# Moving the third last group's last network behind the experts, with step tables of their own for the first and last iterations

**Profile.** One profiled execution on the slowest core, in us unless ns is written; L12 is line 12 of the kernel. 1 busy time (PEld: TensorE's weight loads), 2 busy tenths in 40 slices (PEclk: granted clock), 3 DMA queues, 4 the chain that ended last, 5 costly groups with the idle time before them and its releaser, 6 DMA issues.

```text
span 458.6 us, 12258 instructions
## 1 busy us (share of the span) xinstructions
PE 426.1 (93%) x4876; PEld 364.2 (79%) x4876; DVE 356.2 (78%) x887; ACT 311.2 (68%) x589; POOL 57.3 (12%) x100
## 2 busy tenths in 40 slices
PE   5579999999999999999999999999999999887396
PEld 3369888888989897989888798989798888783285
DVE  5756958987988888987898798887897778548652
ACT  3476648784987759693978578784969398723551
POOL 4002003000310032001400041002300130000012
PEclk9779999999999999999999999999999999998699
DMA  3960000000000000100000000000000000000000
GB/s 109 325 170 25 1 1 1 25 1 1 2 25 13 3 0 0 34 0 0 0 23 11 0 0 23 11 0 2 2 12 3 1 1 1 14 3 0 0 1 23
DMA packets 15361, 10.00 MB, mean 22 GB/s; under 512 B 1078, under 2 KB 13920, under 8 KB 15328
## 3 DMA queue, kind: packets, MB, share of 16 engines
q1 hardware_dynamic: 15328, 9.53, 7.1%
HBM read 8.48 MB, written 1.05 MB: 21 GB/s over the span
## 4 chain that ended last, share of the span: by engine, by line
PE 84%; DVE 7%; ACT 2%; SPq 2%; DMA 2%; issue 2%; POOL 1%; ACTq 0%; POOLq 0%; DVEq 0%
PE pair L598 24%; PE hid L527 7%; PE hid L528 6%; PE hid L529 6%; PE at L708 4%; PE mix L748 3%; PE at L742 3%; PE at L797 3%; PE mix L570 2%; PE mix L809 2%; PE pair L534 2%; PE ra L641 2%; DMA w<-in_L_ffn_w 2%; PE ra L653 2%; PE ra L662 2%
## 5 line engine op out<-in xcount | busy, mean ns | idle before, releaser
L853 ACT ACTIVATE hT<-hid,vecs 128x256 f32<-128x256 f32 x256 | 103.3, 474 | 56.8 <-PE hid L529 55.2
L598 PE MATMUL pair<-w,hT 128*64 128x128 f32 x2048 | 125.1, 275 | 1.2 <-ACT hT L853 1.2
L598 PEld LDWEIGHTS pair<-w,hT 128*64 128x64 f32 x2048 | 110.6, 137 | 18.6 <-issue 14.7
L527 PE MATMUL hid<-slotsT_hi,w_hi 128*128 128x256 f32 x256 | 80.9, 316 | 2.3 <-DVE slotsT_lo L1139 2.3
L528 PE MATMUL hid<-slotsT_lo,w_hi 128*128 128x256 f32 x256 | 72.2, 282 | 0.0
L529 PE MATMUL hid<-slotsT_hi,w_lo 128*128 128x256 f32 x256 | 72.2, 282 | 0.0
L527 PEld LDWEIGHTS hid<-slotsT_hi,w_hi 128*128 128x128 f32 x256 | 48.6, 190 | 11.6 <-issue 10.0
L528 PEld LDWEIGHTS hid<-slotsT_lo,w_hi 128*128 128x128 f32 x256 | 48.8, 190 | 0.3
L529 PEld LDWEIGHTS hid<-slotsT_hi,w_lo 128*128 128x128 f32 x256 | 48.5, 189 | 0.0
L497 POOL TENSOR_TENSOR f_pow<-f_pow_in,power 128x4 f32<-128x4 f32 x8 | 8.1, 1017 | 261.5 <-DVE f_pow_in L1254 261.5
L1065 DVE TENSOR_TENSOR eo<-pair,b_all 128x512 f32<-128x512 f32 x32 | 21.9, 685 | 16.5 <-PE pair L598 16.5
(11 more groups left out here) (235 smaller groups left out, 852.3 us busy)
## 6 DMA issues: line engine op xcount, KB each, us to landing
exps<-in_L_ffn_w SPq DMA_DIRECT2D x4, 512.0 KB, 6.8
w<-in_L_ffn_w SPq DMA_DIRECT2D x4, 512.0 KB, 7.8
ctx_in<-in_ctx SPq DMA_DIRECT2D x8, 128.0 KB, 2.2
x_in<-in_x SPq DMA_DIRECT2D x8, 128.0 KB, 2.2
out<-res SPq DMA_DIRECT2D x8, 128.0 KB, 1.9
KM<-in_L_ffn_fc_q SPq DMA_DIRECT2D x2, 256.0 KB, 4.1
KM<-in_L_ffn_fc_scales SPq DMA_DIRECT2D x2, 256.0 KB, 4.9
Dm<-in_L_ffn_slot_embeds SPq DMA_DIRECT2D x1, 256.0 KB, 2.9
```

Of the source, the lines that this page charges most:

```text
L527: pe.matmul(out, lhsT[0], rhs[0], start=True, stop=False)
L598: ins = pe.matmul(pair[64 * k:64 * k + 64, 128 * b:128 * b + 128], hT[:, p, k, c, 64 * b:64 * b + 64], w2[:, 2 * p + k, c, :], start=(c == ...
L853: ins = act.activation(hT[:, e // 2, e % 2, c, :], hid[half][:, TOK * (c % 2):TOK * (c % 2) + TOK], ACT.Gelu, bias=vecs[:, C_B1 + HC * e + ...
```

**Old kernel.**

| | before |
|---|---|
| time, median of 3 | 460.47 us |
| the profiled execution's own time | 460.53 us |
| its span | 458.6 us |
| TensorE busy / VectorE / ScalarE / GpSimd | 93% / 78% / 68% / 12% |
| last chain: TensorE / VectorE / ScalarE / GpSimd | 84% / 7% / 2% / 1% |
| first product of an expert, in the chain | 27.05 us |
| span's end less the end of the last experts' output product (about 408 us) | about 50 us |

**Reference program.**

```python
x = x + r(layernorm(x), ctx)          # r: decayed running sum of ctx*ctx, times the query
# soft mixture of 8 experts with 64 slots each
logits = xn @ sn.T                    # 64 tokens x 512 slots
dispatch, combine = softmax(logits, over tokens), softmax(logits, over slots)
slots = dispatch.T @ xn
x = x + combine @ (gelu(slots @ w1 + b1) @ w2 + b2)
# cross attention, 16 heads of 8, with a learned temperature for each row and head
s = Q @ K.T / sqrt(8)
t = exp(clip(mlp(mean(s), mean(max(s)), var(softmax(s)))))
x = x + softmax(Q @ K.T / (2 * t)) @ V @ Wo.T + bo
# last network, 128 -> 512 -> 128
x = x + 0.5 * (silu(layernorm(x) @ fc1 + fb1) @ fc2 + fb2)
```

**Modification.** One piece more of the work counts as "ended": the third last group's `feed` (group 5) uses the experts' PSUM banks, and its steps may be placed beyond the last piece of iteration 7, from where they are carried into iteration 8. Iterations 0 and 7 get tables of their own, and all tables have new numbers. In the last group the sums of squares are folded in half on GpSimd, each chunk of the last network has its own bank and its own semaphore count, and the output goes out in two halves. `keep_clock` calls are added and taken away. In the first routing the maxima, exponentials and copies stand in another order. The power of the last network is asked for in two halves, in every group.

```diff
+ENDED = 3
 STEPS_AT = {
-    "pe": {"attend": (0, 2, 4, 5, 10, 13, 20, 21, 22, 25, 27, 27, 29, 31, 32), "feed": (5, 8, 19), "turn": (2,),
-           "route": (4, 14, 14, 19, 22, 27, 28, 28), ...
-           "last_attend": (0, 2, 9, 9, 9, 9, 9, 9, 15, 15, 21, 21, 21, 32, 32), "last_feed": (18, 30, 32)},
+    "pe": {"attend": (0, 3, 5, 6, 10, 13, 21, 22, 23, 25, 27, 27, 29, 31, 32), "feed": (5, 8, 13), "turn": (2,),
+           "route": (5, 5, 13, 19, 23, 27, 28, 28), ...
+           "last_attend": (0, 5, 9, 9, 17, 17, 19, 24, 28, 31, 32, 32, 32, 32, 32), "last_feed": (19, 30, 32),
+           "late_attend": (0, 1, 3, 4, 5, 10, 21, 21, 22, 26, 27, 27, 28, 31, 32), "late_feed": (31, 34, 52),
+           "late_turn": (3,), "early_turn": (0,), "early_route": (5, 5, 13, 21, 21, 27, 28, 32)},
...
+            "late_feed": (11, 30, 47), ...        # dve
+            "late_feed": (33, 38), ...            # act
...
-def iteration(unit, it, experts, stages, steps_first):
-    running, table = [], STEPS_AT[unit]
+def iteration(unit, it, experts, stages, steps_first, carried=()):
+    running, table = list(carried), STEPS_AT[unit]
...
+            elif isinstance(it, int) and it == GROUPS - 1:
+                at = "late_" + name
+            elif isinstance(it, int) and it == 0:
+                at = "early_" + name
...
+    return [(stage, tuple(n - PIECES - 1 for n in at if n > PIECES)) for stage, at in running if at[-1] > PIECES]
...
-            return isinstance(g, int) and g >= GROUPS - 2
+            return isinstance(g, int) and g >= GROUPS - ENDED
...
+        def chunk_bank(g, c):
+            if last(g):
+                return (hid[0][:, :], hid[1][:, :], ra[0], ra[1])[c][:, 0:TOK]
+            return feed_banks(g)[c // 2][:, TOK * (c % 2):TOK * (c % 2) + TOK]
+        last_z = [pair[:, 0:128], mix[:, 0:128]]
...
             # gpsimd, attend
+                if last(g):
+                    for j in range(T):
+                        pool.wait_ge(s["e2_ready"], nth(g, T, j + 1))
+                        folded = slice(0, H if j == 0 else H // 2)
+                        pool.tensor_tensor(e2[:, j, folded, 0:S // 2], e2[:, j, folded, 0:S // 2], e2[:, j, folded, S // 2:S], ALU.add).then_inc(s["e2_folded"], 1)
+                yield
...
-                pool.wait_ge(s["f_pow_asked"], nth(g, 1, 1))
-                pool.tensor_tensor(f_pow[:, :], f_pow_in[:, :], power[:, :], ALU.pow).then_inc(s["f_pow_ready"], 1)
+                for k in range(T):
+                    half = slice(T, 2 * T) if k == 0 else slice(0, T)
+                    pool.wait_ge(s["f_pow_asked"], nth(g, T, k + 1))
+                    pool.tensor_tensor(f_pow[:, half], f_pow_in[:, half], power[:, half], ALU.pow).then_inc(s["f_pow_ready"], 1)
...
             # tensor, route: the first group
+                    if not before(g):
+                        keep_clock((4, 2)[q], hid[0])      # ahead of DT_ready
+                        if not before(g):
+                            keep_clock(1, hid[0])          # ahead of D_dve
+                    if j == 1 and not before(g):
+                        keep_clock(4, pair)                # behind the slot products
...
             # tensor, attend: the last group
+                    keep_clock(3, pair)                    # ahead of y2_ready
+                    keep_clock(1, pair)                    # ahead of y2T_ready
-                        keep_clock(2, pair)
+                        keep_clock(1, pair)
                     keep_clock(6, pair)
+                    pe.wait_ge(s["Dm1_ready"], nth(g, 1, 1))
+                    keep_clock(4, pair)
+                    pe.wait_ge(s["e2_ready"], nth(g, T, 2))
+                    keep_clock(4, pair)
                 pe.wait_ge(s["mean_ready"], nth(g, 1, 1))
...
             # tensor, feed
                 if last(g):
-                    keep_clock(6, pair)
+                    keep_clock(2, pair)
...
+                if last(g):
+                    for c in range(HC):
+                        pe.wait_ge(s["last_u_ready"], c + 1)
+                        for j in range(T):
+                            ins = pe.matmul(last_z[j], uT[:, c, 128 * j:128 * j + 128], fc2[:, c, :], start=(c == 0), stop=(c == HC - 1))
+                            if j == 0 and c == HC - 1:
+                                ins.then_inc(s["z_up"], 1)
...
             # scalar, route
+                row_weights(0)
+                yield
+                if before(g):
+                    row_weights(1)
+                else:
+                    second_weights()
+                yield
+                if before(g):
+                    second_weights()
+                else:
+                    row_weights(1)
...
             # vector, attend: the sums of squares
-                    ins = dve.tensor_reduce(s2[:, j, :], e2[:, j, :, :], AX, ALU.add)
+                    if last(g):
+                        if j == T - 1:
+                            dve.tensor_reduce(s2[:, j, H // 2:H], e2[:, j, H // 2:H, :], AX, ALU.add)
+                        folded = slice(0, H if j == 0 else H // 2)
+                        dve.wait_ge(s["e2_folded"], j + 1)
+                        ins = dve.tensor_reduce(s2[:, j, folded], e2[:, j, folded, 0:S // 2], AX, ALU.add)
+                    else:
+                        ins = dve.tensor_reduce(s2[:, j, :], e2[:, j, :, :], AX, ALU.add)
```

More of the change, by code:

```diff
@@ L90 @@
-    "sp": {"feed": (13,), "route": (10,), "first_route": (7,), "last_feed": (32,)},
+    "pe": {"attend": (0, 3, 5, 6, 10, 13, 21, 22, 23, 25, 27, 27, 29, 31, 32), "feed": (5, 8, 13), "turn": (2,),
+           "route": (5, 5, 13, 19, 23, 27, 28, 28), "later_consts": (4, 24), "first_route": (1, 17, 17, 25, 25, 25, 25, 30),
+           "first_consts": (1, 6), "last_attend": (0, 5, 9, 9, 17, 17, 19, 24, 28, 31, 32, 32, 32, 32, 32),
+           "last_feed": (19, 30, 32), "late_attend": (0, 1, 3, 4, 5, 10, 21, 21, 22, 26, 27, 27, 28, 31, 32),
+           "late_feed": (31, 34, 52), "late_turn": (3,), "early_turn": (0,), "early_route": (5, 5, 13, 21, 21, 27, 28, 32)},
@@ new lines @@
+    "dve": {"attend": (0, 0, 0, 4, 5, 10, 10, 14, 15, 16, 20, 20, 22, 25, 26, 30, 32), "feed": (0, 3, 19), "turn": (0,),
+            "route": (0, 4, 6, 7, 10, 15, 19, 19, 20, 20, 23, 24, 24, 28, 30), "later_consts": (17, 21),
+            "split_later": (1, 12), "first_route": (0, 4, 4, 6, 21, 26, 26, 28, 28, 28, 29, 29, 30, 31, 31),
+            "first_consts": (6, 6, 21), "split_first": (30, 31),
+            "last_attend": (0, 3, 3, 3, 3, 7, 7, 7, 7, 7, 22, 30, 30, 30, 30, 30, 30), "last_feed": (0, 18, 30),
+            "late_attend": (0, 0, 0, 2, 2, 2, 8, 12, 13, 15, 19, 19, 25, 25, 25, 30, 32), "late_feed": (11, 30, 47),
+            "late_turn": (29,), "early_turn": (0,), "early_route": (0, 0, 1, 3, 7, 18, 22, 24, 24, 24, 24, 24, 24, 30, 32)},
@@ new lines @@
+    "act": {"attend": (2, 3, 5, 11, 12, 19, 20, 20, 22, 22, 24, 30, 32), "feed": (7, 7), "turn": (2,),
+            "route": (0, 7, 11, 20, 21, 22, 24, 26, 30, 30), "later_consts": (7, 17), "split_later": (4, 8),
+            "first_route": (9, 22, 22, 27, 29, 31, 32, 32, 32, 32), "first_consts": (13, 13), "split_first": (30, 30),
+            "last_attend": (0, 0, 1, 6, 6, 9, 9, 11, 11, 12, 15, 24, 31), "last_feed": (29, 30),
+            "late_attend": (0, 2, 2, 9, 9, 19, 20, 22, 22, 22, 22, 25, 32), "late_feed": (33, 38), "late_turn": (18,),
+            "early_turn": (1,), "early_route": (2, 18, 18, 22, 22, 22, 24, 26, 28, 30)},
@@ new lines @@
+    "pool": {"attend": (10, 10, 28, 28), "feed": (16,), "turn": (9, 20), "route": (11, 25), "later_consts": (7, 31),
+             "first_route": (1, 14), "first_consts": (10,), "last_attend": (2, 2, 20, 22), "last_feed": (2,),
+             "late_attend": (6, 8, 23, 32), "late_feed": (20,), "late_turn": (26, 27), "early_turn": (17, 17),
+             "early_route": (16, 22)},
+    "sp": {"feed": (5,), "route": (5,), "first_route": (32,), "last_feed": (4,), "late_feed": (34,), "early_route": (32,)},
@@ L135, in all_iterations @@
         iteration(unit, it, experts, stages, steps_first)
+    carried = ()
     for it in range(GROUPS - 2, GROUPS + 2):
-        iteration(unit, it, experts, stages, steps_first)
+        carried = iteration(unit, it, experts, stages, steps_first, carried)
 def build(nc, a, out):
@@ L319, in build @@
             slots_up slots_hi_ready slots_lo_ready r_pow_asked r_pow_ready route_step
[L320 removed]
+            CT_up CT_dve CT_act rC_ready x1b_ready kept_ready h_up h_ready e2_folded res0_ready last_u_up last_u_ready b2_in eo_up eo_ready out_up x2_ready
             V_set V_up V_ready K_up KT_ready KM_ready x2b_ready y2_ready y2T_up y2T_ready Q_up QT_ready mean_ready
@@ L407, in feed @@
             def feed(g):
-                sp.wait_ge(s["res_ready"], nth(g, 1, 2))
-                sp.dma_start(group(out_groups, g), res[:, :, :]).then_inc(s["out_done"], 16)
+                if last(g):
```

(99 more changed lines are left out.)

14 lines of the change are left out of this document (removed).

**After the run.** Faster: a run takes 3.7% less time than it did.

The changed kernel takes 443.71 us (median of 4 runs, 442.08 to 444.59) against 460.56 us: a ratio of 0.963, with a 95% interval from 0.9598 to 0.9662. The profiled execution took 444.42 us, its span is 442.3 us against 458.6 us.

The account below looks back on a forecast made before the run. TensorE was taken to set the pace in steady iterations, short chains through VectorE, ScalarE and GpSimd at both ends. Terms of 4.1, 4.7 and 1.5 us, less 0.7, gave a 9.6 us gain: 450.9 us, range 447.0 to 455.0.

Parts of the forecast that it names:

- The moved network, "I take 4.1 us off": Iteration 7: moving the third last group's last network out takes its first and second products away, a gain of 4.1 us.
- They should fit there, behind the scores.: Tail: the moved network's products, 2.0 and 2.1 us, fit a 10 us stretch where TensorE is busy for 3.79.
- The tail, 4.7 us: Tail: earlier small products 1.2 us, folded squares 1.0, last network's earlier start 0.8 and covered second products 1.7; 4.7 us.
- The start, 1.5 us: First routing: one row exponential ahead of the weights' copy, and slot products at about half of 2.10 us; about 1.5 us.
- I give back 0.7 us: Loss of 0.7 us: GpSimd's power in two instructions ahead of the last attention's, and new loop places as likely to cost.
- The rival, about 462 us: Moved activations delay ScalarE's key copy, VectorE queues, tail lengthens, loop loses 1 us in five iterations; slower by over 0.2%: 0.04.

**Why the prediction missed: the right direction, and little more than half of the gain.**

Forecast were 450.9 us, a gain of 9.6 us, and a range down to 447.0 us. Measured were 443.71 us. The main cause of the outcome is iteration 7: 46.9 us became 40.9 us, the largest of five parts, and it takes two things together, the third last group's last network moved behind the experts and step places for iteration 7 alone that close the gaps left. With the network put back at the places that the loop uses the kernel took 449.29 us, with it moved but the loop's places kept 446.71 us, with both 443.71 us; with the own places and the network back 456.84 us.

The step that failed most is the one on the step places. The forecast took the loop's new places as no gain and had no term for the places of their own that iterations 0 and 7 got. Put back one at a time, they were worth 3.7 us in iteration 7, 1.2 us in iteration 0 and 1.6 us in the loop: 6.5 us together, near the 6.7 us by which the sum of the spans' gains exceeds the forecast. What else was off nearly cancels: the move was worth 1.9 us of iteration 7 for 4.1, iteration 0 won a further 1.5 us and the start 2.1 us for 1.5. In detail:

- **The moved network, "I take 4.1 us off".** The mechanism was right, the step that failed is the term's size. Iteration 7 lost 6.0 us, 3.3 us of busy time and 2.7 us of idle time. The kernel before had 3.28 us of TensorE's idle time in this iteration (46.9 us long, 43.62 us busy), and the forecast counted the work taken out and left the idle time alone, though the iteration was called one "that TensorE fills". By the runs the move by itself is worth 1.9 us of iteration 7, less than forecast: at the loop's places an expert's product then waits 1.8 us for its activation, which stands in ScalarE's queue behind the attention's exponentials and a table load, and the network's second products (2.05 us) had covered that wait. The iteration's own places are worth another 3.7 us. The 0.4 us left lie between the kernel before and the changed one with the network back at the loop's places, and no run isolates them. The own places close gaps, and they work only with the network gone: with it back among them the scores waited 3.9 us for its activations.
- **"They should fit there, behind the scores."** Right that they fit. The tail with the network is 40.9 us long and without it 41.3 us, both at full clock. Only the second products stand behind the scores, where TensorE had waited 6.9 us for the variance; the first stand ahead of the last group's key product. They are the smaller part of what fills the wait: behind the second products, 2.05 us, come 6.42 us of clock passes.
- **The tail, 4.7 us.** In the profiled execution 3.6 us were won (46.7 us became 43.1 us). In the three runs that left the tail as it was and changed only step places elsewhere (in iteration 7, in iteration 0 or in the loop) the tail was 40.8 to 40.9 us long, at least 5.8 us less than before; there the clock stayed full, while in the changed kernel's profile it fell to 0.50 between 428 and 432 us. The tail of 43.1 us came once more, at the same clock of 0.92, with the start's clock passes left out. The forecast's 4.7 us lies between. Of its parts, the four reductions shortened from 4.5 us to 3.8 us (1.0 us was forecast), and the stretch from the last network's scaled input to its result from 6.03 to 4.58 us (1.45 us, for 1.7 us). The clock passes ahead of the last network took 1.38 us for 2.59 us (0.8 us was forecast for them). None of these parts was put back by itself, so what each is worth in the length of the tail is read from the chain and not shown by a run.
- **The start, 1.5 us, by one row exponential less ahead of the copy and slot products at half their time.** Both reasons held, and the size was a little low: the first expert product came 2.1 us earlier. By the order, the slot products of the first half wait only for VectorE's copy; without the added clock passes, at the same half clock as before, they started at 19.48 us for 21.30 us. By the clock, they took 1.13 us for 2.13 us, and from VectorE's first maximum to the first expert product it took 11.97 us with the passes and 12.97 us without. In the changed kernel's own profile this 1.0 us hardly shows, since the experts' weights landed at 18.56 us there and the chain went through them: the first expert product came only 0.2 us later without the passes, in an execution in which they landed 0.7 us earlier. The order was changed in no run by itself.
- **Iteration 0 had no term.** It became 2.7 us shorter. Its own places are worth 1.2 us of it, 0.87 us of them because the transposes of C moved ahead of the first expert product. The rest fits the products that ran at half clock before (1.5 us).
- **"I give back 0.7 us", since new places "are as likely to cost as to win".** This step failed too. Iterations 1 to 6 won 1.9 us, and with the loop's old places put back they took 1.6 us more. The forecast gave no row for its view of them. The power in two instructions does cost more GpSimd time (702 ns twice for 1017 ns once), but in the changed kernel's profile neither half is on the chain that ended last. In four runs whose tail kept the full clock the last network's two halves are on it with 1.39 us, so a small cost is real there.
- **The rival, about 462 us.** It did not come: the key copy on ScalarE began at 402.02 us, right at the end of its product, so no activation of the moved network stood in its way, and the loop became shorter by 1.9 us and not longer by 5.

In one sum: forecast 4.1 + 4.7 + 1.5 - 0.7 = 9.6 us; found 6.0 + 3.6 + 2.1 + 2.7 + 1.9 = 16.3 us. Of the 6.7 us that were missed, 2.7 us are iteration 0, 2.6 us the loop, 1.9 us iteration 7 and 0.6 us the start, less the 1.1 us that the tail fell short.

**What to carry to other kernels.**

When work leaves an iteration of a saturated engine, price it by the iteration's length, not by the work: read its idle time as well, since a chain through the other engines may keep the length (here 3.4 us of work was worth 1.9 us), and a new order of the rest may take the gaps away on top (another 3.7 us). Iterations that differ from the loop, the first and the last, deserve places of their own in each engine's queue, and they must be tried together with what was moved. Before clock passes at a start are judged by two profiles, it has to be seen which arrival the chain goes through in each: here most of 1.0 us of gain was hidden by weights that landed 0.7 us later.

**What the runs showed of the hardware.**

TensorE's granted clock fell in the tail of the changed kernel although the engine was busy for most of the time. The two rows at the fall:

```profile
424.00:428.00 4.00, 3.11 (x75) 2.84 (x73) 2.82 (x8) 3.53 (x6) 0.00 (x0) 0.97 0.01 4
428.00:432.00 4.00, 3.53 (x16) 3.12 (x17) 1.39 (x8) 0.90 (x3) 0.19 (x1) 0.50 0.00 0
```

The clock of 0.50 is the lower of the two levels, 1.2 GHz. With iteration 7 at the loop's places, the same tail kept 1.00 through 3.50 and 3.08 busy us of 4:

```profile
428.00:432.00 4.00, 3.50 (x78) 3.23 (x76) 2.52 (x7) 3.01 (x5) 0.00 (x0) 1.00 0.00 0
432.00:436.00 4.00, 3.08 (x24) 2.82 (x25) 1.69 (x11) 1.30 (x4) 0.38 (x1) 1.00 0.00 0
```

It is worth about 2.2 us (tails of 43.1 and 40.9 us). Of the changed kernel's own four runs, the two with a mean clock of 1.00 took 442.08 and 442.99 us, those with 0.992 and 0.996 took 444.42 and 444.59 us. What decides between them stays open. The Trainium skill, in "TensorE: Matmul & The Clock Gate", Part 1, says that the throttled state is the default and that activity releases it; the kernel before agrees, with 0.50 between 428 and 432 us behind 4 us in which TensorE was not busy at all. The fall of the changed kernel came behind 3.11 busy us of 4, with no such idle stretch ahead of it.
